# A post-norm decoder layer with experts: router folded into the output projection, residual on TensorE, the router's choice by replacing and largest-eight rows

**Profiler page.** The page is one execution under the profiler, slowest core; times in us unless marked ns, Lnnn a source line. Parts: engine busy times, 40 slices in busy tenths (PEclk is TensorE's granted clock), DMA queues, the critical chain, the costliest instruction groups (busy, mean ns, idle before and its releaser), DMA issues. The chain is left out here.

```text
span 609.0 us, 14584 instructions
## 1 busy us (share of the span) xinstructions
PE 538.7 (88%) x4048; PEld 503.2 (83%) x4048; DVE 420.1 (69%) x973; ACT 337.8 (55%) x666; POOL 285.5 (47%) x264
## 2 busy tenths in 40 slices
PE   5999999999779999998648999999999999999600
PEld 4988988889668888887438999999999999999500
DVE  2636666555457888886536888888788888888236
ACT  2433333333225666654236787878778877878405
POOL 5551111111110566667620467676776556676623
PEclk9999999999969999998557999999999999999955
DMA  8699999900000223232379899999999999998477
GB/s 279 243 387 386 385 384 386 384 10 0 1 1 1 83 100 119 80 112 97 126 227 311 229 269 255 258 253 262 255 265 246 258 258 267 260 268 199 53 197 235
DMA packets 91834, 127.70 MB, mean 210 GB/s; under 512 B 6736, under 2 KB 62992, under 8 KB 91808
## 3 DMA queue, kind: packets, MB, share of 16 engines
q1 hardware_dynamic: 76320, 107.22, 53.3%
q0 software_dynamic: 14592, 19.93, 16.2%
q10 hardware_dynamic: 896, 0.23, 0.2%
HBM read 62.58 MB, written 64.78 MB: 209 GB/s over the span
## 5 line engine op out<-in xcount | busy, mean ns | idle before, releaser
L602 POOL DMA_INDIRECT expert_sum<-yb,home_row x80 | 162.3, 2029 | 109.6 <-DVE home_row L1524 79.6
L345 PE MATMUL ps<-gT_h,w_h 128*128 128x256 f32 x320 | 95.3, 298 | 1.8 <-issue 1.3
L347 PE MATMUL ps<-gT_h,w_l 128*128 128x256 f32 x320 | 92.0, 288 | 0.0
L346 PE MATMUL ps<-gT_l,w_h 128*128 128x256 f32 x320 | 91.9, 287 | 0.0
L345 PE MATMUL ps<-w_h,h_h 128*128 128x256 f32 x320 | 90.7, 283 | 1.2 <-DVE h_l L1517 1.2
L346 PE MATMUL ps<-w_l,h_h 128*128 128x256 f32 x320 | 90.6, 283 | 0.0
L347 PE MATMUL ps<-w_h,h_l 128*128 128x256 f32 x320 | 90.5, 283 | 0.0
L1517 DVE TENSOR_TENSOR h_l<-hf,h_h 128x1024 fp32r<-128x1024 f32 x40 | 49.0, 1225 | 35.5 <-ACT h_h L1168 35.5
L558 POOL DMA_INDIRECT expert_rows<-x_all,idx x64 | 63.9, 999 | 19.0 <-issue 15.0
L1161 ACT ACTIVATE hf<-ps,b1s 128x256 f32<-128x256 f32 x160 | 62.9, 483 | 8.9 <-PE ps L347 8.6
L345 PEld LDWEIGHTS ps<-gT_h,w_h 128*128 128x128 f32 x320 | 62.9, 197 | 2.4 <-issue 1.5
(11 more groups left out here) (239 smaller groups left out, 1329.9 us busy)
## 6 DMA issues: line engine op xcount, KB each, us to landing
expert_rows<-zeros SPq DMA_DIRECT2D x32, 1152.0 KB, 14.2
w1f<-in_L_ffn_w SPq DMA_DIRECT2D x40, 512.0 KB, 4.9
w2f<-in_L_ffn_w SPq DMA_DIRECT2D x40, 512.0 KB, 6.1
xg<-expert_rows SPq DMA_DIRECT2D x40, 288.0 KB, 3.9
total<-expert_sum SPq DMA_DIRECT2D x16, 256.0 KB, 5.6
x_all<-in_x SPq DMA_DIRECT2D x8, 256.0 KB, 7.7
expert_sum<-x_all SPq DMA_DIRECT2D x8, 256.0 KB, 3.1
expert_sum<-total SPq DMA_DIRECT2D x4, 512.0 KB, 5.3
```

The source lines that it names most:

```text
L345: pe.matmul(o, ah, bh, start=first, stop=False)
L346: pe.matmul(o, ah, bl, start=False, stop=False)
L347: return pe.matmul(o, al, bh, start=False, stop=last)
L602: pool.indirect_dma_start(out=sums[p], out_offset=bass.IndirectOffsetOnAxis(ap=home_row[:, p, c:c + 1], axis=0), in_=yb[:, p, c], in_offse ...
```

**Old kernel.**

| | us |
|---|---|
| median of 3 runs (607.64 to 608.17) | 607.94 |
| the profiled execution, its own time | 610.81 |
| its span | 609.0 |
| TensorE matmul busy | 538.7 (88%) |
| VectorE busy | 420.1 (69%) |
| ScalarE busy | 337.8 (55%) |
| GpSimd busy | 285.5 (47%) |

**Reference program.**

```python
# x (2, 1024, 256); context (2, 64, 256); three residual blocks, each followed by a layer norm
x = layernorm(x + attention(x))                       # one head of 256, full softmax over 1024 keys
x = layernorm(x + cross_attention(x, ctx, ctx, mask)) # 16 heads of 16, 64 keys, causal and padding mask
x = layernorm(x + experts(x))

def cross_attention(...):
    out = einsum('bhqk,bhkd->bhqd', softmax(scores), V)
    return out.reshape(B, Sq, 256) @ Wo.T

def experts(h):                                       # 16 experts, 4 for each token
    probs = softmax(h @ router_w + router_b)
    topw, topi = top_k(probs, 4)
    topw = topw / sum(topw)
    combine = sum(one_hot(topi, 16) * topw[..., None], axis=2)
    for e in range(16):
        acc += (gelu(x @ w1[e] + b1[e]) @ w2[e] + b2[e]) * combine[:, e, None]
    return acc
```

**Change tried.** The router's weights, with the mean over the features taken out, are folded into the output projection at setup: 16 columns (Wo times the router) stand in the middle of the projection's 256. The residual is added by TensorE, as a product of the turned rows of the first norm (already there for the queries, copied by ScalarE) with an identity that carries the router's columns beside it; so the same bank holds the sum and the logits before the division by the deviation. VectorE multiplies the logits by the root. The turning of the normalized rows, the router's own product, the residual step, and two copies to the row buffer go; the norm writes the row buffer itself. The choice is a largest-eight, a replacement of the four largest, and a comparison; the four places are a largest-eight of the places of the chosen experts (counted from one, so that the largest of the rest is zero). The shares for the biases are packed once in each half by ScalarE. VectorE's and TensorE's lists are in another order, with the choice at skew 4 throughout, and GpSimd sends a tile at skew 4 instead of 5.

```diff
 
         f = lambda ap: ap.bitcast(F32)
+
+        def router_of(kc):
+            return x1w[:, kc, (1 - kc) * P:(1 - kc) * P + E]
+
+        def halves(ap):
+            return ap.rearrange("p (a d) -> p a d", a=2)
+
+        summed = ps[:, 7, 0:2 * YP].rearrange("p (a c) -> p a c", c=YP)[:, :, 0:P]
 
         def store_tiles(q, half, src, a, size):
...
-            steady = [(1, causal), (3, root2), (5, dispatch)]
-            ending = [(5, dispatch_first), (3, root2), (5, dispatch_rest)]
+            steady = [(1, causal), (3, root2), (4, dispatch)]
+            ending = [(4, dispatch_first), (3, root2), (4, dispatch_rest)]
             pool.wait_ge(ld_zero, 16 * (E * CAP // (4 * SLOT) + 3))
-            for t in range(NT + 5):
-                for skew, fn in steady if t < NT + 1 else ending:
+            for t in range(NT + 4):
+                for skew, fn in steady if t < NT + 2 else ending:
                     if 0 <= t - skew < NT:
                         fn(t - skew, (t - skew) % 2, (t - skew) // 2)
...
+                pe.wait_ge(c_pool, 1)
+                pe.wait_ge(ld_r, 16 * 3)
+                for kc in range(KD):
+                    mm = pe.matmul(ps[:, 4, D:D + E], ones[:], rw[:, kc], start=kc == 0, stop=kc == KD - 1)
                 mm.then_inc(c_pe, 1)
...
+                for kc in range(KD):
+                    for kd in range(KD):
+                        mm = pe.matmul(ps[:, 5, D + kc * E:D + (kc + 1) * E], n_x[:, 3, kd, kc * P:(kc + 1) * P], router_of(kd),
+                                       start=kd == 0, stop=kd == KD - 1)
                 mm.then_inc(c_mm, 1)
...
 
             def project(t, p, k):
+                pe.wait_ge(coca, done(t))
+                pe.wait_ge(x2, freed(t) + 1)
+                pe.wait_ge(lgb, freed(t) + 1)
+                pe.matmul(ps[:, 7, 0:YW], oT[:, 0], woT[:, 0], start=True, stop=False)
+
+                pe.wait_ge(x1a, done(t))
+                for kc in range(KD):
+                    mm = pe.matmul(ps[:, 7, kc * P:kc * P + YP], x1q[:, p, kc], x1w[:, kc], start=False, stop=False)
+                mm.then_inc(x1u, 1)
                 pe.wait_ge(coc, done(t))
-                pe.wait_ge(cres, freed(t) + 1)
-                pe.wait_ge(x2t, freed(t) + 1)
-                for kc in range(KD):
-                    mm = pe.matmul(ps[:, 7, 0:D], oT[:, kc], woT[:, kc], start=kc == 0, stop=kc == KD - 1)
-                mm.then_inc(cy, 1)
-                if isinstance(t, int) and t == NT - 1:
-                    pe.wait_ge(csub, done(NT - 1))
-                    pe.wait_ge(lst, done(NT // 2 - 1))
-                    turn_shares(0, 0)
-
-            def turn_x2(t, p, k):
-                pe.wait_ge(x2, done(t))
-                pe.wait_ge(x2t, freed(t) + 1)
-                for kc in range(KD):
-                    mm = pe.transpose(ps[:, 7, D + kc * P:D + (kc + 1) * P], xs[:, p, kc * P:(kc + 1) * P], ident[:])
-                mm.then_inc(t2, 1)
-
-            def logits(t, p, k):
-                pe.wait_ge(x2t, done(t))
-                pe.wait_ge(lgb, freed(t) + 1)
-                pe.wait_ge(co, done(upto(t, 1)))
-                for kc in range(KD):
-                    mm = pe.matmul(ps[:, 5, LG:LG + E], x2T[:, p, kc], rw[:, kc], start=kc == 0, stop=kc == KD - 1)
-                mm.then_inc(lg_ps, 1)
+                pe.matmul(ps[:, 7, 0:YW], oT[:, 1], woT[:, 1], start=False, stop=True).then_inc(cy, 1)
...
-            pe.wait_ge(ld_b2, 16 * 7)
-            pipeline(pe, NT, [(1, cscores), (4, logits), (3, turn_o), (2, cturn_p), (3, project), (2, cattend_first),
-                              (0, cquery), (2, cattend_rest), (4, positions), (3, turn_x2)])
+            pe.wait_ge(ld_b2, 16 * 4)
+            pipeline(pe, NT, [(1, cscores), (3, turn_o), (2, cturn_p), (4, positions), (3, project), (2, cattend_first),
+                              (0, cquery), (2, cattend_rest)])
...
-                act.activation(oT[:].rearrange("p k c -> p (k c)"), ps[:, 6, 0:D], ACT.Copy).then_inc(coc, 1)
+                act.activation(oT[:, 0], ps[:, 6, 0:P], ACT.Copy).then_inc(coca, 1)
+                act.activation(oT[:, 1], ps[:, 6, P:D], ACT.Copy).then_inc(coc, 1)
...
-            def x2_turned(t, p, k):
-                act.wait_ge(t2, done(t))
-                act.wait_ge(lg_ps, freed(t))
-                act.activation(x2T[:, p].rearrange("p k c -> p (k c)"), ps[:, 7, D:2 * D], ACT.Copy).then_inc(x2t, 1)
-
-            def keep_x2(t, p, k):
-                act.wait_ge(x2, done(t))
-                act.activation(x_all[:, ds(p * TPB + k, 1), 0:D], xs[:, ds(p, 1), :], ACT.Copy).then_inc(x2k, 1)
+            def x1_again(t, p, k):
+                act.wait_ge(x1u, freed(t))
+                act.activation(x1q[:, p], x1T[:, :, ds(p * S + k * P, P)], ACT.Copy).then_inc(x1a, 1)
...
+
+            def pack_shares(half):
+                act.wait_ge(lsh, done(half * (NT // 2) + NT // 2 - 1))
+                act.activation(shares[:, half].rearrange("p b (a e) -> p b a e", e=2 * E),
+                               x_all[:].rearrange("p (b a) c -> p b a c", b=B)[:, :, half * 4:half * 4 + 4, D:RW], ACT.Copy).then_inc(sh_in, 1)
...
-            pipeline(act, NT, [(4, x2_turned), (4, keep_x2), (3, o_out), (2, p_out), (4, neg_max), (4, rexps), (1, cexps), (4, top_sum), (0, q_out)],
-                     ramp=[(4, x2_turned), (4, keep_x2), (3, o_out), (2, p_out), (0, q_out), (4, neg_max), (4, rexps), (1, cexps), (4, top_sum)], ramp_steps=RAMP)
+                act.activation(top[:, p], mx8[:, p, PAD:PAD + K], ACT.Exp, bias=lmax[:, p:p + 1], accum_out=wsum[:, p:p + 1]).then_inc(lws, 1)
+
+            pipeline(act, NT, [(4, neg_max), (4, rexps), (4, top_sum), (3, o_out), (2, p_out), (1, cexps), (2, x1_again), (0, q_out)],
+                     ramp=[(4, neg_max), (4, rexps), (4, top_sum), (3, o_out), (2, p_out), (0, q_out), (1, cexps), (2, x1_again)], ramp_steps=RAMP)
...
+                    dve.wait_ge(ident_ok, 1 + KD)
+                    for kc in range(KD):
+                        step(dve.scalar_tensor_tensor(router_of(kc), ps[:, 4, D:D + E], -1.0 / D, rw[:, kc], ALU.mult, ALU.add))
...
+                    step(dve.tensor_copy(woT[:, :, P:P + E], ps[:, 5, D:D + KD * E].rearrange("p (k e) -> p k e", e=E)))
...
                                   hinv[:, p].unsqueeze(2).broadcast_to([P, HEADS, DK]), ALU.mult).then_inc(co, 1)
 
-            def residual2(t, p, k):
+            def stats2(t, p, k):
                 dve.wait_ge(cy, done(t))
-                dve.tensor_tensor(yres[:, p], ps[:, 7, 0:D],
-                                  x_all[:, ds(p * TPB + k, 1), 0:D].rearrange("p a d -> p (a d)"), ALU.add).then_inc(cres, 1)
-
-            def stats2(t, p, k):
-                dve.wait_ge(cres, done(t))
-                dve.bn_stats(bn[:, p], yres[:, p]).then_inc(cbns, 1)
+                dve.bn_stats(bn[:, p], summed).then_inc(cbns, 1)
 
...
             def norm2(t, p, k):
                 dve.wait_ge(crst, done(t))
-                dve.wait_ge(t2, freed(t))
-                dve.wait_ge(x2k, freed(t))
-                dve.tensor_scalar(xs[:, p], yres[:, p], mv[:, p, 0:1], rstd[:, p:p + 1], ALU.subtract, ALU.mult).then_inc(x2, 1)
+                dve.tensor_scalar(halves(x_all[:, ds(p * TPB + k, 1), 0:D].rearrange("p a d -> p (a d)")), summed, mv[:, p, 0:1], rstd[:, p:p + 1],
+                                  ALU.subtract, ALU.mult).then_inc(x2, 1)
 
             def logits_out(t, p, k):
-                dve.wait_ge(lg_ps, done(t))
+                dve.wait_ge(crst, done(t))
                 dve.wait_ge(lex, freed(t))
-                dve.tensor_tensor(lg[:, p], ps[:, 5, LG:LG + E], rb[:], ALU.add).then_inc(lgb, 1)
+                dve.scalar_tensor_tensor(lg[:, p, 0:E], ps[:, 7, P:P + E], rstd[:, p:p + 1], rb[:], ALU.mult, ALU.add).then_inc(lgb, 1)
 
             def largest(t, p, k):
 
                 dve.wait_ge(lgb, done(t))
                 dve.wait_ge(lws, freed(t))
                 dve.sem_inc(passed, 1)
-                dve.max(mx8[:, p], lg[:, p]).then_inc(l8, 1)
-
-            def chosen(t, p, k):
+                dve.max(mx8[:, p, PAD:PAD + 8], lg[:, p, 0:E]).then_inc(l8, 1)
+
+            def without_top(t, p, k):
+
                 dve.wait_ge(l8, done(t))
                 dve.sem_inc(passed, 1)
-                dve.max_index(ix8[:, p], mx8[:, p], lg[:, p]).then_inc(li8, 1)
-
-            def chosen_float(t, p, k):
-                dve.wait_ge(li8, done(t))
-                dve.tensor_copy(ixf[:, p], ix8[:, p, 0:K]).then_inc(lif, 1)
-
-            def one_hot(t, p, k):
-                dve.wait_ge(lif, done(t))
-                dve.tensor_tensor(oh[:, p], iota16[:].unsqueeze(1).broadcast_to([P, K, E]),
-                                  ixf[:, p].unsqueeze(2).broadcast_to([P, K, E]), ALU.is_equal).then_inc(loh, 1)
+                dve.match_replace(rest[:, p], mx8[:, p, 0:8], lg[:, p], TAKEN).then_inc(lrest, 1)
 
             def chosen_mask(t, p, k):
```

(108 more changed lines are left out.)

21 lines of the change are left out of this document (9 added, 12 removed).

**Predicted.** It took TensorE as nearest to a bound in cross-attention (96 us busy of 99). Tiles -6 us, tail -4 us and setup +0.5 us summed to -9.5 us: 598.5 us, between 594 and 604.5.

**Outcome.** Run time went down by 0.76%.

Beside four runs of the kernel before (median 608.06 us, 607.64 to 608.47) the changed kernel took 604.02 us (median of 4 runs, 602.91 to 604.39): a ratio of 0.9924, 95% interval 0.9906 to 0.9941, or 3.6 to 5.7 us less. The forecast was 9.5 us less. In a later comparison, with the same two kernels on the chip of the last experiments, the medians were 609.51 and 602.89 us, a ratio of 0.9893 (0.9872 to 0.9914). The intervals meet between 0.9906 and 0.9914, which is some 5.2 to 5.7 us of 608.

A forecast was written before the change was run, and what follows sets the result against it.

The forecast's parts named there:

- TensorE sets the step of cross-attention: Cross-attention: TensorE is nearest to a bound, 96 us busy of 99, VectorE 82; a tile takes 7.11 us.
- 0.4 us a tile less on TensorE: Cross-attention, TensorE: products of 0.62 and 0.44 us go, 0.58 + 0.06 us come; net about -0.4 us a tile.
- Some 15 tiles: Cross-attention: the shorter TensorE step counted for some 15 tiles, giving -6 us.
- The tail, 4 us: After the last root: six sends left instead of ten, up to -5 us, of which -4 us was counted.
- the wait for the last tile's places: End of cross-attention: this wait keeps one microsecond of the up to 5 us from four fewer sends.
- The setup, 0.5 us: Setup: extra small products and the earlier wait for the router's weights cost perhaps +0.5 us.
- The way to slower: Cross-attention: logits wait for GpSimd's root behind four sends; 7.7 us a tile, kernel 613 us; chance of slower 0.08.

**Why the prediction was too high.**

**Main cause of the measured outcome.** The kernel became faster because TensorE's list for one tile of cross-attention became 0.37 us shorter (twelve tiles in 81.56 us instead of 85.96, the same within 0.05 us in each trace of either kernel), and because the sends start one step earlier, so that the experts begin 40.3 to 41.6 us after the last tile's scores instead of 45.0 to 45.5. The setup gives about 1 us back for folding the router. That makes 4.4 + 4.3 - 1.1 = 7.6 us by these three terms, on the average of two traces of each kernel; the whole spans of these traces differ by 5.6 us, and the two timed comparisons showed 4.0 and 6.6 us. The direction and both mechanisms were as forecast. What failed is the size of the terms: the steps of cross-attention were put at 6 us and gave 4.4, the setup was put at 0.5 us and cost 1.1, and the earlier sends, put at 4 us, gave 2.5 to 3.8.

- *TensorE sets the step of cross-attention: right, and shown for the changed kernel.* With the two residual products done a second time, into memory that nobody reads, TensorE's list grew by 0.59 us and the tile by 0.49 us, and the time rose to 609.74 us, beside 609.34 us for the kernel before. With VectorE's new choice alone put into the old kernel the time stayed (609.37 beside 609.34), but that took only 0.17 us a tile off VectorE and says little by itself. In the changed kernel VectorE waits for TensorE in every step:

```profile
DVE hinv L1352 <- PE ps L857: 16.7, 16, 3.4
...
DVE lg L1381 <- POOL rstd L565: 3.7, 1, 3.7
```

  (The waits of the changed kernel: who waited for whom, us in total, times, longest us.) The first line is VectorE waiting for the values' products, once for each of the 16 tiles.

- *0.4 us a tile less on TensorE: near, but by luck, from a subtraction that was wrong on both sides.* The forecast took the busy times of the two products that go, 0.62 + 0.44 us, against 0.64 us that come. By the rows, busy times of TensorE overlap the next product. Between starts the two hold the list for 0.36 + 0.37 us, and the projection with the residual takes 0.53 us more than without. So the products make 0.20 us. Most of the rest is a wait that the forecast did not have: before, TensorE's turning stood for some 0.2 us in each tile until VectorE's norm had ended, and without the turning the positions' products in front of it hold the list for 0.23 us instead of 0.42. The Trainium skill's page "TensorE: Matmul & The Clock Gate", section "Back-to-back issue gap", says that the spacing of products is set by weight loads and products together, pipelined; this trace agrees: the router's four products of only 16 columns, each with a weight load of 128 columns, held the list for 0.36 us. The page's figure of about 81 ns at 128 columns is not this case's: the eight float32 turnings of the probabilities hold the list for 0.87 us, 0.109 us each, and the measurement decides.

- *Some 15 tiles: the most mis-sized term.* The forecast multiplied by 15 and said 6 us; 4.4 us came, from twelve tiles. The stretch from the first to the fourth tile's scores gained nothing that can be told from its spread (22.6 and 23.1 us before, 24.2 and 22.9 after): by the lists, only the last of its three steps holds any of the work that the change takes away, the first tile's projection and turning. Its spread goes with the clock. TensorE was granted 1.2 GHz for 13.7 us of it in the first trace of the changed kernel and in the one of the old kernel with the new choice alone, which have the longest stretches (24.15 and 24.06 us), and for 10.2 us in the other six traces, of both kernels (22.6 to 23.8 us). The last tiles' shorter steps are in the tail below. By these terms the forecast was 1.6 us too high here and 0.6 us in the setup, and the tail's sum was 0.3 us too low.

- *The tail, 4 us: near in its sum (4.3 us), and the account of it was only half right.* Fewer sends behind the last root do count: with the sends put back by one step the experts began 44.07 us after the last scores, 2.5 to 3.8 us later than with the change. Some 0.7 us of the tail's gain are not the sends': with them put back the last send began 33.4 us after the last scores, where the kernel before had 34.1 and 34.2. And the forecast held back one microsecond for the wait for the last tile's places, and missed that the new order puts the last root behind two sends that wait themselves: ready at 290.8 us, it began at 294.3, and VectorE stood still for 3.66 us. With the root put in front the last send came 0.9 to 2.1 us earlier after the last scores, yet the rows were read 5.6 us after its end instead of 4.3, and the experts began no earlier than in the better trace of the changed kernel. Why this scatter landed later was not tried; sends one behind another are not enough for it, since with the sends put back ten of them stood in a row and the rows were read 4.4 us after the last one's end.

- *The setup, 0.5 us: twice that.* The products that fold the router and their waits lengthen TensorE's setup list by 1.06 us.

- *The way to slower, VectorE's logits waiting each step for GpSimd's root: did not happen in the steady steps.* The list of waits has it once, for the last tile, at 3.7 us.

- *What stays open.* The three terms make 7.6 us and the spans of the same traces differ by 5.6. The other 2 us lie in the rest of the way to the first scores (0.6 us), in the stretch to the fourth tile's scores (0.6 us) and in the experts' part (0.9 us: 289.0 and 287.6 us before, 288.7 and 289.6 after). None of the three is more than two traces of one kernel differ by. In the last two it goes with the granted clock: the experts' part is 288.4 to 289.6 us where the clock fell to 1.2 GHz once more behind the experts' first block, and 287.6 to 287.9 us where it did not, and each kernel's list of TensorE was seen both ways. So nothing shows that the later stages give time back; whether the change makes such falls likelier, eight traces do not tell. Which part of this is in the timed runs, with their 4.0 and 6.6 us, is open, since they have no trace each.

**What to carry to other kernels.**

Where one engine's list is full, price a change by start-to-start spacing on that engine, both what goes and what comes, and count only the tiles that run in the steady step. When work is moved up by a pipeline step, look at the last tile by itself: an in-order engine may now wait for the moved work in front of something that was ready. Before explaining a microsecond, trace the unchanged kernel twice and compare stage by stage, with the granted clock of each stage beside its length.

**What the runs showed of the hardware that was not expected.**

- Twelve steady tiles repeat to 0.01 to 0.05 us from run to run, while the way to the first scores differs by 1.7 us and the experts' part by 1.4 us in two traces of one program. The 1.4 us go with a second fall of the granted clock to 1.2 GHz, from 327.1 to 330.5 us, in one of the two.
- A send that waits for VectorE begins 0.8 us after the step that releases it ended (291.26 to 292.07 us, 298.23 to 299.06), while a send behind another begins after 0.30 us. Sends are busy for 0.96 us each and start 1.26 us apart. The Trainium skill's page "Perfetto Trace Analysis", section "GPSIMD Engine Instruction", advises timing GpSimd by the spacing of starts and not by the reported duration; here the two differ, 1.26 against 0.96 us.
- Replacing a whole list of choice steps by fewer ones took 22 instructions off VectorE in eleven tiles and only 1.9 us of its busy time: small steps overlap their neighbours.
